# A new order of work in the attention slots of a cross-attention and mixture-of-experts kernel

**Profiler page.** How to read it: one execution, slowest core, us unless ns; L and a number is a source line. 1 busy time by engine, 2 the same in 40 slices (tenths; PEclk the granted TensorE clock), 3 DMA queues, 4 the chain that set the end, 5 groups by cost and what they waited for, 6 DMA issues and landing times. The chain is left out here.

```text
span 443.5 us, 9911 instructions
## 1 busy us (share of the span) xinstructions
PE 372.8 (84%) x2608; PEld 341.4 (77%) x2608; DVE 321.6 (73%) x1349; ACT 275.5 (62%) x646; POOL 237.8 (54%) x377
## 2 busy tenths in 40 slices
PE   2559988999998999899899989978895999999850
PEld 1359888888898988888888989866674888888640
DVE  2466777877877886887788778976678677777582
ACT  1146666666767666676666776664674787787540
POOL 1062232565565565656656655543777766666460
PEclk9969999999999999999999999999999999999985
DMA  4943633725727628438347266040222453334828
GB/s 156 294 130 128 235 115 157 239 81 223 231 63 260 188 83 286 144 122 287 88 177 261 76 217 171 13 98 13 61 76 77 115 130 91 91 86 136 287 67 260
DMA packets 57526, 66.65 MB, mean 150 GB/s; under 512 B 5856, under 2 KB 49136, under 8 KB 57472
## 3 DMA queue, kind: packets, MB, share of 16 engines
q1 hardware_dynamic: 53120, 56.99, 40.7%
q0 software_dynamic: 4320, 8.92, 6.0%
q10 hardware_dynamic: 32, 0.10, 0.1%
HBM read 53.88 MB, written 12.11 MB: 149 GB/s over the span
## 5 line engine op out<-in xcount | busy, mean ns | idle before, releaser
L1307 PE MATMUL ps<-attention,ctx_sb 128*128 128x128 f32 (+1 forms) x832 | 114.2, 279 | 15.2 <-ACT attention L724 8.9
L1307 PEld LDWEIGHTS ps<-attention,ctx_sb 128*128 128x128 f32 (+1 forms) x832 | 102.5, 191 | 20.3 <-issue 10.4
L641 POOL DMA_INDIRECT parts<-mbias,blk_x x71 | 69.9, 984 | 35.1 <-ACT mbias L794 26.7
L574 POOL DMA_INDIRECT rows_in<-kept,place x64 | 68.9, 1077 | 20.4 <-issue 10.8
L724 ACT ACTIVATE attention<-ps 128x512 f32<-128x512 f32 x96 | 55.2, 594 | 35.0 <-PE ps L1289 35.0
L541 POOL TENSOR_TENSOR rstd<-ve,minus_half 128x2 f32<-128x2 f32 x32 | 25.0, 781 | 75.8 <-DVE ve L930 75.8
L871 DVE CUSTOM_DVE_ANT_0 attention<-ps,mbias 128x1608 f32<-128x1608 f32 x32 | 58.6, 1832 | 7.3 <-issue 7.3
L1289 PE MATMUL ps<-ident,attention 128*128 128x128 f32 (+1 forms) x416 | 61.0, 273 | 0.0
L701 ACT ACTIVATE attention<-attention,ebias 128x1601 f32<-128x1601 f32 x32 | 52.1, 1629 | 10.2 <-DVE ebias L889 10.0
L1273 PE MATMUL ps<-ctxt_high,gt_high 128*128 128x402 f32 x128 | 48.7, 381 | 9.6 <-DVE wr_sb L1105 6.2
L1216 DVE SCALAR_TENSOR_TENSOR mbias<-mbias,ps 128x256 f32<-128x256 f32 x71 | 29.9, 421 | 29.0 <-ACT mbias L781 29.0
(11 more groups left out here) (149 smaller groups left out, 812.7 us busy)
## 6 DMA issues: line engine op xcount, KB each, us to landing
ctxt_in<-ctx_cols SPq DMA_DIRECT2D x16, 800.5 KB, 6.3
mbias<-mbias_dram SPq DMA_DIRECT2D x16, 800.5 KB, 5.1
ctx_sb<-ctx_rows SPq DMA_DIRECT2D x16, 768.0 KB
blk_x<-rows_in SPq DMA_DIRECT2D x71, 65.0 KB, 1.9
attention<-parts SPq DMA_DIRECT2D x8, 512.0 KB, 5.8
x_in<-x SPq DMA_DIRECT2D x16, 128.0 KB, 4.4
wup_in<-w_up_t SPq DMA_DIRECT2D x8, 256.0 KB, 4.8
out<-base_all SPq DMA_DIRECT2D x8, 256.0 KB, 5.5
```

The source lines that it names most:

```text
L574: pool.indirect_dma_start(rows_in, bass.IndirectOffsetOnAxis(ap=place[:, c, u:u + 1], axis=0), kept[:, u % KEPT, c], None).then_inc(s_scat ...
L641: pool.indirect_dma_start(parts, bass.IndirectOffsetOnAxis(ap=blk_x[:, m % XR, D:D + 1].bitcast(I32), axis=0), blk_y[:, m % YR], None).the ...
L1307: last = pe.matmul(ps_o[:, 0:P], ctx_sb[0:n, j, t], probs_t[0:n, t * P:(t + 1) * P], start=t == 0, stop=t == KT - 1)
```

**Timings so far.**

- median of 3 runs: 446.13 us (444.86 to 447.12)
- the profiled execution's own time: 445.29 us
- its span: 443.5 us
- busy, TensorE matmul: 372.8 us (84%)
- busy, VectorE / ScalarE / GpSimd: 321.6 / 275.5 / 237.8 us
- TensorE busy from 60 to 260 us: 181.39 of 200 us
- TensorE busy from 300 to 443 us: 116.98 of 143 us
- granted TensorE clock, 60 to 300 us: 1.00
- VectorE busy from 100 to 140 us: 32.12 of 40 us

**Computes.**

```python
def _L0_xattn_ref(hm_tokens, text_tokens, text_mask, Wq, bq, Wk, bk, Wv, bv):
    Q = hm_tokens @ Wq + bq
    K = text_tokens @ Wk + bk
    V = text_tokens @ Wv + bv
    scores = jnp.einsum('bqd,bkd->bqk', Q, K) / jnp.sqrt(jnp.float32(d))
    scores = jnp.where(text_mask[:, None, :] == 0, jnp.float32(NEG), scores)
    attn = jax.nn.softmax(scores, axis=-1)
    return jnp.einsum('bqk,bkd->bqd', attn, V)

def _L0_ffn_ref(x, norm_scale, w_router, w_up, w_down):
    xn = rms_norm(x, norm_scale)
    scores = (xn @ w_router.T).astype(jnp.float32)
    scores_topk, idx = jax.lax.top_k(scores, TOP_K)          # 2 of 8
    weights = jax.nn.softmax(scores_topk, axis=-1)
    up = moe_linear(xf, ids, w_up)                           # 128 -> 512
    u, gate = jnp.split(up, 2, axis=-1)
    h = u * jax.nn.silu(gate)
    down = moe_linear(h, ids, w_down)                        # 256 -> 128
    out = jnp.sum(down * weights[..., None].astype(down.dtype), axis=-2)
    return out + skip

x = x + _L0_xattn_ref(_layernorm(x), ctx_1024, mask_BxS2_ik0, ...)   # x: (16, 256, 128), ctx: (16, 1601, 128)
x = x + _L0_ffn_ref(_layernorm(x), ...)
```

**Change tried.** No operation of the computation is added or removed. The slots of TensorE, ScalarE and VectorE are split into an even and an odd form with their own orders. TensorE makes the scores in two halves of two chunks, with the x transposes, the value product, turn 0, the query product and turn 1 between them in an even slot, and the value product, turn 0 and the turned row in an odd one; the router product lies behind the first turns or context products. ScalarE copies turned probabilities ahead of the norm of unit u-2 in even slots. VectorE does the layer norm statistics of unit u-1 ahead of the maximum. The load of x is issued one batch earlier, and the GpSimd work is put in another order.

```diff
--- before.py
+++ after.py
@@ -381,14 +381,15 @@
@@ load, on SyncE
-            def load(i, j):
-
-                b = 2 * i + j
+            def load_x(b):
 
                 wait(sp, s_xn1, b - 1)
                 wait(sp, s_xb, b - 1)
-                sp.dma_start(x_in[:, j], x_tiles[b]).then_inc(s_x[j], 16)
-
+                sp.dma_start(x_in[:, b % 2], x_tiles[b]).then_inc(s_x[b % 2], 16)
+
+            def load(i, j):
+
+                b = 2 * i + j
                 wait(sp, s_ctxt_low, b)
                 sp.dma_start(ctxt_in[:], ctx_cols[b]).then_inc(s_ctxt, 16)
                 if isinstance(i, int) and b == 0:
@@ -397,6 +398,9 @@
                 wait(sp, s_max, QT * (b - 1))
                 sp.dma_start(mbias[:, j, 0:SK], mbias_dram[b].partition_broadcast(P)).then_inc(s_mbias[j], 16)
 
+                if b + 1 < B:
+                    load_x(b + 1)
+
...
@@ slot, on GpSimd
             def slot(u):
 
-                slot_first(u // 4, u % 4)
-                b = (u - 6) // 2
-                turn = range(4 * b + 2 * (u % 2), 4 * b + 2 * (u % 2) + 2) if u >= 6 else ()
-                if turn:
-                    scatter(turn[0])
-                slot_second(u // 4, u % 4)
-                if turn:
-                    scatter(turn[1])
-                if u % 2 == 0 and 4 <= u:
-                    count_batch((u - 4) // 2)
-                if u % 2 == 1 and 5 <= u:
-                    name_results((u - 5) // 2)
+                b = u // 2
+                coefficients(u // 4, u % 4)
+                if u % 2 == 0:
+                    if b >= 3:
+                        scatter(4 * (b - 3))
+                    if b >= 2:
+                        count_batch(b - 2)
+                        name_results(b - 2)
+                    if b >= 3 and u != 2 * B + 2:
+                        scatter(4 * (b - 3) + 1)
+                else:
+                    if b + 2 < B:
+                        rstd_of_x((b + 2) // 2, b % 2)
+                    if b + 1 < B:
+                        make_xb((b + 1) // 2, (b + 1) % 2)
+                    if b >= 3:
+                        scatter(4 * (b - 3) + 2)
+                        scatter(4 * (b - 3) + 3)
...
@@ ln2_var, on VectorE
                 dve.wait_ge(s_mv2, u + 1)
+
+                wait(dve, s_rs2, u)
...
@@ on TensorE
-            def prep_xt(i, j, routed):
+            def prep_xt(i, j):
 
                 b = 2 * i + j
                 pe.wait_ge(s_xn1, b + 1)
 
-                wait(pe, s_lg, routed)
+                wait(pe, s_lg, 2 * b - 4)
+                wait(pe, s_spot, b - 3)
                 wait(pe, s_gtc, b)
                 for t in range(QT):
                     last = pe.transpose(ps_misc[:, t * P:(t + 1) * P], xn1[:, j, t, 0:D], ident[:])
@@ -1259,20 +1331,22 @@
                 pe.wait_ge(s_xtc, b + 1)
                 pe.matmul(ps_misc[:, 0:SQ], wqk_sb[:], xt_sb[:], start=True, stop=True).then_inc(s_gt, 1)
 
-            def score(i, k):
+            def score(i, k, chunks):
 
                 u = 4 * i + k
                 j = k // 2
-                pe.wait_ge(s_gtc, 2 * i + j + 1)
-                pe.wait_ge(s_ctxt_low, 2 * i + j + 1)
-
-                wait(pe, s_max, u)
-                for c in range(SCORE_CHUNKS):
+                if 0 in chunks:
+                    pe.wait_ge(s_gtc, 2 * i + j + 1)
+                    pe.wait_ge(s_ctxt_low, 2 * i + j + 1)
+
+                    wait(pe, s_max, u)
+                for c in chunks:
                     products = ((gt_high, ctxt_high), (gt_high, ctxt_low), (gt_low, ctxt_high))
                     for m, (queries, keys) in enumerate(products):
                         last = pe.matmul(ps_scores[:, c], queries[:, j, (k % 2) * P:(k % 2 + 1) * P],
                                          keys[:, j, c * CW:(c + 1) * CW], start=m == 0, stop=m == len(products) - 1)
-                last.then_inc(s_scores, 1)
+                if SCORE_CHUNKS - 1 in chunks:
+                    last.then_inc(s_scores, 1)
 
             def turn(i, k, g):
 
@@ -1314,46 +1388,86 @@
                 pe.wait_ge(s_rtc, 4 * i + kk + 1)
                 pe.matmul(ps_misc[:, 0:E], xnt[:, kk % 2], wr_sb[:], start=True, stop=True).then_inc(s_logits, 1)
 
```

More of the change, by code:

```diff
@@ L383, in _ @@
         def _(sp):
+            def load_x(b):
+                wait(sp, s_xn1, b - 1)
+                wait(sp, s_xb, b - 1)
+                sp.dma_start(x_in[:, b % 2], x_tiles[b]).then_inc(s_x[b % 2], 16)
             def load(i, j):
                 b = 2 * i + j
[L388 to L390 removed]
                 wait(sp, s_ctxt_low, b)
@@ L522, in rstd_of_x, with coefficients @@
                 pool.tensor_tensor(rstd1[:], ve1[:], minus_half[:], ALU.pow).then_inc(s_rs1, 1)
[L524 to L533, removed]
+            def coefficients(i, k):
                 u = 4 * i + k
@@ L652, in _ @@
                 if m + 2 == LATE_SLOTS[3]:
-                    name_results(B - 1)
-                    for n in range(2):
-                        scatter(TOP_K * (UNITS - 3) + n)
+                    for n in range(TOP_K + 1):
+                        scatter(TOP_K * (UNITS - 4) + 1 + n)
                 if m == LAST_RANK:
@@ L702, in exp_unit, with copy_turned_row, copy_probs_t @@
                                accum_out=esum[:, k:k + 1]).then_inc(s_exp, 1)
-            def slot(i, k):
-                u = 4 * i + k
-                nxt = (i, k // 2 + 1) if k < 2 else (i + 1, 0)
-                prep = k % 2 == 0 and is_unit(u + 2)
+            def copy_turned_row(u):
+                act.wait_ge(s_rt, u + 1)
+                wait(act, s_logits, u - 1)
+                act.activation(xnt[:, u % 2], ps_misc[:, 0:P], ACT.Copy).then_inc(s_rtc, 1)
+            def copy_probs_t(u, g):
+                act.wait_ge(s_turned, GROUPS * u + g + 1)
+                if g == 0:
+                    wait(act, s_pv, u)
+                act.activation(probs_t[:, g * BANK:(g + 1) * BANK], ps_turn[:, g % 2], ACT.Copy).then_inc(s_pt_act, 1)
@@ new lines, in copy_o, with second_gate @@
+            def copy_o(u):
+                act.wait_ge(s_pv, u + 1)
+                wait(act, s_attn, u - 1)
+                act.activation(o_t[:, u % 2], ps_o[:, 0:P], ACT.Copy).then_inc(s_ot, 1)
+            def second_gate(u):
+                act.wait_ge(s_sd, u + 1)
+                wait(act, s_gates, u - 1)
+                act.activation(e2[:, u % 2], sdiff[:], ACT.Exp).then_inc(s_e2, 1)
+            def even_slot(i, k):
+                u = 4 * i + k
+                if is_unit(u + 2):
+                    prep_xt(*((i, 1) if k == 0 else (i + 1, 0)))
+                if is_unit(u):
+                    copy_probs_t(u, 0)
+                    copy_probs_t(u, 1)
@@ L721, in slot @@
[L721 to L727, removed]
+                    copy_turned_row(u - 2)
+                if is_unit(u):
+                    copy_probs_t(u, 2)
@@ new lines, in even_slot @@
+                if is_unit(u - 2):
+                    add_skip(u - 2)
+                if k == 2 and is_unit(u):
+                    split_up_weights(i)
+                if is_unit(u + 1):
+                    exp_unit(i, k + 1)
+                if is_unit(u):
+                    copy_o(u)
+                if is_unit(u - 2):
+                    second_gate(u - 2)
+            def odd_slot(i, k):
+                u = 4 * i + k
+                if is_unit(u - 2):
+                    norm_unit(u - 2)
+                    copy_turned_row(u - 2)
+                if is_unit(u):
+                    copy_probs_t(u, 0)
+                if is_unit(u - 2):
+                    add_skip(u - 2)
+                if is_unit(u):
+                    copy_probs_t(u, 1)
+                    copy_probs_t(u, 2)
+                if is_unit(u + 3):
+                    split_ctxt(i + 1, k // 2)
@@ L730, in slot @@
                 if is_unit(u):
-                    act.wait_ge(s_pv, u + 1)
-                    wait(act, s_attn, u - 1)
-                    act.activation(o_t[:, k % 2], ps_o[:, 0:P], ACT.Copy).then_inc(s_ot, 1)
+                    copy_o(u)
                 if is_unit(u - 2):
[L737 to L742, removed]
+                    second_gate(u - 2)
+            def slot(i, k):
+                (even_slot, odd_slot)[k % 2](i, k)
             def split_ctxt(i, j):
@@ L1014, in slot @@
                 if prep:
                     split_ctxt(*nxt)
-                if k == (3 if i < PAIRS - 1 else 2) and is_unit(u):
-                    split_up_weights(i)
-                if not prep and is_unit(u - 3):
-                    gates_sum(i, k - 3)
-                if ln1:
-                    ln1_stats(*ahead)
-                if not prep and is_unit(u - 3):
+                if is_unit(u - 1):
+                    post_sum(i, k - 1)
+                    post(i, k - 1)
+                    ln2_stats(i, k - 1)
@@ L1023, in slot @@
+                if is_unit(u):
+                    last_probs_t(i, k)
```

(106 more changed lines are left out.)

49 lines of the change are left out of this document (27 added, 22 removed).

**Forecast.** TensorE was taken to bound the 32 attention slots; its idle time of 0.81 us a slot made 26 us, of which 19 were counted as gained. It predicted 427 us, 419 to 438 in 8 of 10 cases.

**Effect.** New time over old: 0.9316, so faster.

The changed kernel took 416.27 us (median of 4 runs, 415.66 to 416.63) against 446.62 us for the kernel before (444.86 to 448.94 in 4 runs): a ratio of 0.9316, 95% interval 0.9271 to 0.9362. It is 30.4 us faster; the forecast was 427 us in a range of 419 to 438, so the gain was larger than the range allowed. The two executions shown in the profiles took 445.29 and 416.63 us.

A forecast was written before the change was run, and what follows sets the result against it.

The forecast's parts named there:

- TensorE sets the pace, and the removed waits are the gain: 32 attention slots: TensorE, busy about nine tenths of 60 to 260 us, sets the pace; the change removes its waits' causes.
- The discount of the gain: Attention slots: 19 of 26 us counted as gained, since ScalarE's exponential, output copy and norm can still delay the turned row.
- the sum of 26 us: TensorE's idle time of 18.7 us in 200 us, 0.81 us a slot, taken over all 32 attention slots.
- The price of a stop: TensorE's attention slots: listed idle time of 0.81 us a slot taken as what the stops cost.
- Its count of slots: Attention phase: the idle time of 0.81 us a slot was applied to all 32 slots.
- the x transposes, early: TensorE: placed ahead of the router, they lose the 7.2 us wait behind the router product and the reading of its logits.
- The filler between ScalarE's copies: Context products' 6.0 us wait: the 0.594 us copy of a turn hides behind half a score, about 1.1 us, or another turn.
- The tail copy: Last context product's 4.7 us wait for VectorE: the copy comes right behind the bias, while context products still run.
- The late exponential fits: Even slot: the exponential ends near 8.5 us, next slot's first turn is wanted at about 9.4; fits by under 1 us.
- The strongest way to the other side: Later maximum and exponential, or VectorE's statistics, miss the next first turn by about 1.0 us a slot: 452 us; slower 0.08.

**Why the prediction was wrong in size and right in direction.**

**The main cause of the 30 us.** TensorE sets the pace of the attention slots, and in every pair of slots it stopped about three times for a result of another engine. With the new order it does not stop at all: its matmul rows are busy for 180.00 of 180 us from 60 to 240 us, against 163.00 before, and a pair of slots takes 15.19 us, against 17.38. Over the attention slots this moved the start of the expert phase from 294.3 to 264.4 us. ScalarE's exponential and copies and VectorE's maximum kept their lengths.

**TensorE sets the pace, and the removed waits are the gain.** This step held. With the scores made in one piece again the kernel took 439.42 us, 22 us more, and with VectorE's tail copy put back behind its other work 427.76 us, 11 us more, each with the waits of TensorE that the edit brings. With the x transposes and the query product placed late, behind the router and two groups of context products, it took 438.14 us, again 22 us more. The three losses add up to 55 us, more than the 30 us of gain: the parts are not separate shares. VectorE's statistics ahead of the maximum, the new place of the router product, the earlier load of x and the order on GpSimd were not tested by themselves.

**The discount of the gain.** The prediction summed the listed idle time of TensorE to 26 us and counted 19 of it as gained, since ScalarE's row of exponential, output copy and norm might delay the turned row. That did not happen. From 60 to 240 us the turned row waits for nothing, and the 2.0 us in three waits near the start of the expert phase stand in the kernel before as well, with 2.5 us. This term, 7 us, was a guess with no row behind it. It is the larger part of the miss of 11 us, but not the whole: the range reached down to 419 us, a gain of 27 us, which allowed for all of the 26. That the time fell below the range is due to the sum of 26 us, which was too low.

**The price of a stop.** The prediction took 0.81 us of listed idle time a slot as the whole price of the stops, where 1.10 was measured (2.19 / 2). Its count of slots was off the other way: 32 slots of 1.10 us would be 35 us, and the 30 us measured are those of 27, since the first and last slots gained little. With the true price and its own count it would have forecast too much, so the 26 us came as near to 30 as they did in part by luck. The listed idle time runs from the end of one matmul's row to the start of the next, while matmuls without a wait start before the last one has ended. One stop of the kernel before shows it in the timeline of TensorE:

```profile
142.90 0.29 PE L1315 MATMUL ps<-wr_sb,xnt 128*128 128x8 f32 x2
143.73 1.13 PE L1307 MATMUL ps<-attention,ctx_sb 128*128 128x128 f32 x8 [0.54 <-ACT attention L724]
144.69 0.71 PE L1289 MATMUL ps<-ident,attention 128*128 128x128 f32 x5
145.24 1.06 PE L1307 MATMUL ps<-attention,ctx_sb 128*128 128x128 f32 x8
```

Where nothing waits, in the kernel after, the context products start 0.14 us after the router product does (125.14 and 125.28 us); here it is 143.73 - 142.90 = 0.83 us, which is 0.69 us lost where 0.54 is listed. The eight products behind the stop also take 0.07 us more than the eight of the last row. Over whole pairs, the excess over 15.19 us stands here beside the idle time between the matmul rows from 60 to 240 us (180 us less the busy time), with every stop counted from 0.06 us on:

| kernel | us a pair | excess | idle a pair | stops a pair | excess less idle, a stop |
|---|---|---|---|---|---|
| before | 17.38 | 2.19 | 1.64 | 3.9 | 0.14 |
| before, tail copy moved alone | 17.12 | 1.93 | 1.38 | 3.8 | 0.14 |
| scores in one piece | 16.74 | 1.55 | 1.14 | 2.0 | 0.21 |
| x preparation placed late | 16.71 | 1.52 | 1.19 | 2.0 | 0.16 |
| tail copy put back | 16.05 | 0.86 | 0.59 | 1.0 | 0.27 |

A stop costs 0.14 to 0.27 us more than its row says, here a quarter to a half on top of the idle time. The table is measured; that it is all the overlap of neighbouring matmuls is argued from the one stop above.

The weight loads judge better. They were busy for 156.08 us of the 180 before and 176.09 after, a ratio of 1.128, for the matmul rows 1.104, and for the pairs 1.144. With the scores in one piece the three ratios to the kernel after are 1.098, 1.073 and 1.102, and with the tail copy put back 1.052, 1.038 and 1.057:

```profile
60.00:240.00 180.00, 167.69 (x1268) 160.31 (x1267) 144.59 (x723) 121.49 (x243) 92.89 (x177) 1.00 0.56 187
```

```profile
60.00:240.00 180.00, 173.36 (x1325) 167.36 (x1323) 151.50 (x754) 129.76 (x253) 99.56 (x186) 1.00 0.58 193
```

The first row is the kernel with the scores in one piece, the second the one with the tail copy put back. The Trainium skill, "Perfetto Trace Analysis", section "Identifying the Most-Contended Engine", says that matmul busy time is not a good measure of how close a kernel is to its roofline, and names MFU (the share of peak arithmetic) and the busy share of the weight loads to use in its place. This case's traces agree on the weight loads, by the ratios above; MFU was not worked out. Read from the trace of before alone, the loads were idle for 23.9 of 180 us, 13.3% or 2.31 us of a pair, 0.12 us over the 2.19 gained. In the other four kernels of the table too the idle time of the loads lies above the excess, by 0.13 to 0.28 us.

**Why each wait went.** The prediction said that the x transposes, early, no longer stand behind the reading of the logits. That wait is gone. The kernel with the x transposes and the query product placed late does not price it: there the x transposes waited 3.2 us in 180 us, while the next scores waited 9.6 us for VectorE's split of a query product that came later than in the kernel before, where they had no such wait. How much of the 30 us the early place brings over the old one stays open. The filler between ScalarE's copies was judged right: with the scores in one piece the waits for the norm (8.1 us) and for the copy of a turn (4.2 us) came back. The tail copy was judged right too, but it depends on the rest: moved alone in the kernel before it brought 5.5 us (441.74 us, interval of the ratio 0.9821 to 0.9951) and left part of its wait to the next scores. Copying turned probabilities ahead of the norm on ScalarE, a part named in the change, is no cause while the scores come in halves: with the norm put first again the kernel took 415.34 us.

**The late exponential fits.** The forecast was a slack under 1 us. In an even slot of the kernel after:

```profile
125.28 1.64 ACT L702 ACTIVATE attention<-attention,ebias 128x1601 f32<-128x1601 f32 x1 [0.69 <-DVE ebias L930]
126.81 0.18 ACT L702 ACTIVATION_READ_ACCUMULATOR attention<-attention,ebias 128x1 f32 x1
```

It ends at 126.99 us, and the next slot's first turn starts at 127.81 us without a wait: 0.8 us. From 60 to 240 us the slack is 0.80 to 0.87 us behind every even slot and 1.12 to 1.14 us behind every odd one. The prediction put the end of the exponential at 8.5 us of the slot, though the two terms that it gives, 4.1 and about 4 us, add up to 8.1; counted from the slot's first score at 118.48 us, the trace has 8.5, and 9.3 for the first turn. The strongest way to the other side, a slot longer by 1.0 us and 452 us in all, needed this slack to be negative.

**What to carry to other kernels.**

On an engine that sets the pace, sum the idle time between its rows and add a quarter to a half for stops between short matmuls (here 0.14 to 0.27 us a stop). Compare the idle time of the weight loads, which here lay a little above what a pair could gain in all five kernels. Discount the sum only for a wait that a row gives, and count only the slots in which the stops stand. In a software pipeline of engines that each work in order, cut the longest block that waits for nothing (here the scores) into pieces and lay them where TensorE would otherwise wait for a copy it has just asked for. Do not expect the parts of such an order to add up: with the scores in one piece 22 us were lost, with the tail copy late 11, and the tail copy moved alone in the kernel before had brought 5.5. And when a part is taken back to price it, put it exactly where it was; a place that is later still measures something else.

**What the runs showed of the hardware.**

TensorE ran with no idle time in its matmul rows from 60 to 240 us and kept a granted clock of 1.00, its full level of 2.4 GHz, while VectorE was at 159.93 and ScalarE at 137.10 of 180 us and the DMA queues moved 202 GB/s against 176 before. Two of the long operations were not stretched measurably by the denser schedule: VectorE's maximum took 1828 ns against 1832, and ScalarE's exponential 1635 against 1629.
